# Layer 2 expert stage: seven of the late shared blocks moved in between the routed blocks

## The chip, the cores and the metric

The kernel runs on one core of one Trainium2 chip. The metric is the time of one execution in microseconds (us), measured on the device; the median of three runs of the kernel before is 2497.6 us (2495.45 to 2498.66).

## The reference

The program is four layers of attention and feed-forward on 2048 tokens (16 tiles of 128) of width 256, all float32. The change touches the feed-forward part of layer 2 alone: a mixture of experts with 32 routed experts and one shared expert. A token goes to its four best experts, and every token also goes through the shared one. In the reference:

```python
gu = jnp.einsum('ech,ehf->ecf', buf, w13)          # buf: each expert's tokens
g, u = jnp.split(gu, 2, axis=-1)
act = jax.nn.silu(g) * u
eo = jnp.einsum('eci,eih->ech', act, w2)
routed = jnp.zeros_like(x).at[tok].add(out_slots * flat_w[order][:, None])
shared = jax.nn.silu(x @ shared_gate_w) * (x @ shared_up_w) @ shared_down_w
out = residual + (routed + shared).reshape(B, S, Hd)
```

Here x is the normalized input, 256 wide, and the hidden width of an expert is 128. The result is added to the residual stream.

## The kernel before

The residual stream stays in SBUF as `const["x"]`, 128 partitions by 16 tiles by 256. The stage is `block_experts` (L517), called from `program` with a list, `work`, of blocks of 128 rows. There are two kinds.

A *routed* block is 128 rows of the table `xg` in device memory, in which the tokens have been sorted by expert; there are 96 of them, each with one expert. SP loads its rows into `xs` (four buffers, L576). A *shared* block is one tile of 128 tokens, which lies in SBUF already as `xn`; there are 16, one for each tile. Both take the same path through the engines: PE transposes the rows (L618), ACT copies them to SBUF as `xgT` with a scale for each channel (L670), PE multiplies with the gate and up weights (L625), ACT takes the silu of the gate (L677), DVE multiplies it with the up part (L702), PE transposes the product (L644), DVE copies it to SBUF (L718), PE multiplies with the down weights (L635). All experts' weights are in SBUF, the shared one as number 32. For a routed block PE's sequencer first reads the expert's number from a table (`which`, L602).

Then the kinds differ. The result of a routed block is copied by ACT into `ys` (L683) and written by SP to its rows of the table `y` in device memory (L581). The result of a shared block is added by DVE straight to `const["x"]` (L710).

When all routed results have landed in `y` (POOL waits for the four semaphores `y_out`), POOL gathers them back to the tokens: 64 indirect transfers, one for each of 16 tiles and four choices (L591), into a ring of `GR = 8` buffers `yg`. DVE waits until all shared blocks have been added (`shared_read`), and then adds each gathered tile, times its weight, to `const["x"]` (L733). Gather number i waits until addition i - 8 is through. When all engines are done the stage ends, and layer 3 begins with a normalization.

No planner orders this work. Every engine walks the list `work` in its order, in a software pipeline written out by hand: in step n PE does the transposes of block n + 1, the gate and up matmuls of block n, the down matmuls of block n - 2 and the second transpose of block n - 1. Hence the order of the list is the order on every engine. SP's queue holds routed blocks only: the load of routed block r waits for the transposes of routed block r - 4, and between the loads stand the writes, six blocks behind.

`block_experts` is also called for layer 0, with routed blocks alone; that call is not changed.

Of the kernel before, what the change touches and what calls it, by code (L numbers as in the profile page):

```python
# [23 lines left out]
NT = TOK // P  # L24
# [264 lines left out]
def router_tiles(kept, const, w_dram, E, bias_dram=None):  # L289

    tiles = {"w": kept.sb("rw", [P, KD, E]), "order": kept.sb("rorder", [P, E]), "count_up": kept.sb("rcount", [P, P]),
             "blocks_of": kept.sb("rblocks", [P, THR]), "in": kept.sem("r_in"), "n_in": 4 + (bias_dram is not None)}
    loads = [(tiles["w"][:, :, :], w_dram, tiles["in"]),
             (tiles["order"][:, :], const["order_dram"][:, 0:E], tiles["in"]),
             (tiles["count_up"][:, :], const["count_up_dram"], tiles["in"]),
             (tiles["blocks_of"][:, :], const["blocks_of_dram"], tiles["in"])]
    if bias_dram is not None:
        tiles["bias"] = kept.sb("rbias", [P, E])
        loads.append((tiles["bias"][:, :], bias_dram[0, :].partition_broadcast(P), tiles["in"]))
    return tiles, loads  # L300
# [1504 lines left out]
def project(nc, name, const, xT, w_dram):  # L1805

    with ExitStack() as ctx:
        sp = Space(nc, ctx, name)
        w = sp.sb("w", [P, KD, D])
        po = [sp.ps(f"po{i}", [P, 2, D]) for i in range(4)]  # L1810
        w_in = sp.sem("w_in")
        done = sp.sem("done")
        added = sp.sem("added")
        with nc.Block() as block:
            @block.sync
            def _(sync):
                sync.dma_start(w[:, :, :], w_dram).then_inc(w_in, 16)

            @block.tensor
            def _(pe):  # L1820
                pe.wait_ge(w_in, 16)
                for i in range(NT // 2):
                    if i >= 4:
                        pe.wait_ge(added, i - 3)
                    for t in (2 * i, 2 * i + 1):
                        for k in range(KD):
                            last = nc.tensor.matmul(po[i % 4][:, t % 2, :], xT[:, k, t * P:(t + 1) * P], w[:, k, :],
                                                    start=(k == 0), stop=(k == KD - 1))
                    last.then_inc(done, 1)

            @block.vector
            def _(dve):
                for i in range(NT // 2):
                    dve.wait_ge(done, i + 1)
                    nc.vector.tensor_tensor(const["x"][:, 2 * i:2 * i + 2, :], const["x"][:, 2 * i:2 * i + 2, :],
                                            po[i % 4][:, :, :], ALU.add).then_inc(added, 1)
# [7 lines left out]
NBLK = 2 * HB * QT  # L1844
# [460 lines left out]
def program(nc, a, out):  # L2305

    with ExitStack() as ctx:
# [13 lines left out]
        def slots(kept):  # L2321
            return (kept.sb("slot_d", [P, NT, 4], I32), kept.sb("slot", [P, NT, 4], I32), kept.sb("wt", [P, NT, 4]),
                    kept.sem("dispatched"), [kept.sem(f"y_out{i}") for i in range(4)])

        def sender(n_rows, slot_d, dispatched):

            return lambda i: dispatch_row(nc, xn, xg, n_rows, slot_d, i // 4, i % 4, dispatched)

        ALL_SENT = 16 * NT * 4
        with ExitStack() as layer:  # L2330
            E, I, NBLK = 16, 176, 80
# [18 lines left out]
            with ExitStack() as experts:  # L2350
# [4 lines left out]
                work = [("routed", b) for b in range(NBLK)]  # L2355
# [23 lines left out]
        with ExitStack() as layer:  # L2379
            E, NBLK = 32, 96  # L2380
            kept = Space(nc, layer, "l2")
            table = kept.sb("table", [1, NBLK], I32)
            slot_d, slot, wt, dispatched, y_out = slots(kept)
            w_loaded = kept.sem("w_loaded")
            o = kept.sb("o", [P, NT, D])
            fT = o[:, :, :].rearrange("p t d -> p (t d)").rearrange("p (k c) -> p k c", k=KD)
            tiles, loads = router_tiles(kept, const, a["L2_gate"], E)
            normalize(nc, "n2f", xn, const, xn, fT, 1e-6, True, a["L2_ffn_norm"], add_src=True, prefetch=loads)
            route_slots(nc, "r2", const, fT, tiles, E, 4, slot_d, slot, wt, cap=2 * TOK * 4 // E,
                        blocks=(table, NBLK))  # L2390
            wres = kept.sb("wres", [P, E + 1, 6 * P])
            resident = [(wres[:, e:e + 11, :], a["L2_resident"][:, e:e + 11, :], w_loaded) for e in range(0, E + 1, 11)]
            linear_attention(nc, "a2", const, xT, {k: a["L2_" + k] for k in ("wq", "wk", "wv")}, o, resident,
                             sender(NBLK * P, slot_d, dispatched))
            normalize(nc, "n2o", o, const, o, xT, 1e-6, True, a["L2_attn_norm"])
            project(nc, "p2", const, xT, a["L2_wo"])
            work = [("shared", t, E) for t in range(NT // 2)] + [("routed", b) for b in range(NBLK)] + \
                [("shared", t, E) for t in range(NT // 2, NT)]
            block_experts(nc, "e2", const, xn, wres, [(w_loaded, 16 * len(resident))], P, table, work, xg, y, slot, wt, 4,
                          a["L2_ffn_norm"], rows_in=(dispatched, ALL_SENT))  # L2400
        with ExitStack() as layer:
# [142 lines left out]
```

## Time and profile before

| | us |
|---|---|
| median of three runs | 2497.6 |
| profiled execution: time | 2506.14 |
| profiled execution: span, first to last instruction | 2504.3 |
| PE busy, share of the span | 1978.5 (79%) |
| DVE busy | 1347.0 (54%) |
| ACT busy | 1255.2 (50%) |
| POOL busy | 728.5 (29%) |

PE, DVE, ACT and POOL are the matmul, vector, scalar and gpsimd engines; PEld is PE's load of weights, SP the engine that issues most transfers, and an engine's name with a q is its sequencer. Busy time is a mean over the whole program; the stages have different limits, so the stage of the change has to be cut out of the trace by its times.

### The profile page before, as it was taken

The page shows a single profiled execution, that of the slowest core. Times are in us where ns is not written, and L with a number is a line of the kernel's source. Part 1 is how long each engine was busy: PE and PEld are TensorE (multiplying, and loading weights), DVE is VectorE, ACT ScalarE, POOL GpSimd, SP SyncE. Part 2 cuts the span into 40 slices and gives each one's busy share as a digit, 9 for nine tenths or more (in the row PEclk, how much of TensorE's full clock was granted, in tenths as well). Part 3 has the DMA queues.
Part 4 walks back from the last instruction along what each step waited for, and adds up shares of the span by engine and source line. Part 5 has one row for each costly group of instructions (what it writes and reads, how often), then busy time and mean ns, then how long its engine had stood idle before and what let it go on. Part 6 is the DMA issues. An engine that isn't in the chain of part 4 may idle for free. (4 is left out here: it accounts for less than half of the span.)

```text
span 2504.3 us, 39829 instructions
## 1 busy us (share of the span) xinstructions
PE 1978.5 (79%) x11560; PEld 1547.7 (62%) x11560; DVE 1347.0 (54%) x4434; ACT 1255.2 (50%) x3970; POOL 728.5 (29%) x571
## 2 busy tenths in 40 slices
PE   3698799976489999999998996475999324997787
PEld 3366566654268877877787875365788322665665
DVE  2677422245368777877786226455333446776144
ACT  1388533321467777777775212175477210887221
POOL 0234200045344434444441001172000541333045
PEclk7799999997599999999999997597899756999788
DMA  6411133334100000000000110160255320000644
GB/s 267 177 44 49 64 95 93 93 103 148 42 1 1 1 1 1 1 1 1 1 1 16 45 51 9 73 257 28 67 160 161 99 83 0 29 6 4 210 154 130
DMA packets 96050, 173.40 MB, mean 69 GB/s; under 512 B 18074, under 2 KB 73695, under 8 KB 94192
## 3 DMA queue, kind: packets, MB, share of 16 engines
q1 hardware_dynamic: 77424, 126.99, 15.0%
q0 software_dynamic: 18432, 44.05, 5.7%
q8 instruction: 95, 1.56, 0.3%
q14 instruction: 99, 0.81, 0.1%
HBM read 112.27 MB, written 65.01 MB: 71 GB/s over the span
## 5 line engine op out<-in xcount | busy, mean ns | idle before, releaser
L1499 ACT ACTIVATE a_s<-a_s,a_nmax 128x128 f32<-128x128 f32 (+1 forms) x512 | 226.5, 446 | 41.6 <-DVE a_nmax L1556 41.2
L950 POOL DMA_INDIRECT f_yg<-y,l_slot x128 | 127.1, 993 | 382.1 <-issue 365.1
L702 DVE TENSOR_TENSOR e_hid<-e_gate,e_pG 128x128 f32<-128x128 f32 (+1 forms) x192 | 59.3, 309 | 241.8 <-ACT e_gate L677 241.8
L1556 DVE CUSTOM_DVE_ANT_0 a_s<-a_ring,all_cmask 128x128 f32<-128x128 f32 (+1 forms) x512 | 157.7, 349 | 46.2 <-PE a_ring L1415 46.2
L2267 DVE SCALAR_TENSOR_TENSOR a_s<-a_s,a_rinv,a_g 128x128 f32<-128x128 f32 (+1 forms) x256 | 168.5, 699 | 4.5
L989 ACT ACTIVATE f_gate<-f_pg 128x512 f32<-128x512 f32 x60 | 35.9, 598 | 224.9 <-PE f_pg L868 224.9
L2248 DVE CUSTOM_DVE_ANT_0 a_s<-a_pS,all_cmask 128x128 f32<-128x128 f32 (+1 forms) x256 | 81.0, 353 | 121.5 <-PE a_pS L2049 121.5
L284 POOL DMA_INDIRECT xg<-late_xn,l_slot_d x128 | 127.4, 995 | 38.2 <-issue 38.2
L591 POOL DMA_INDIRECT e_yg<-y,l_slot x64 | 60.6, 946 | 266.5 <-SPq L565 246.6
L2078 PE MATMUL a_pout<-a1w_wo,a_oT 128*128 128x256 f32 x512 | 132.0, 380 | 2.7 <-ACT a_oT L2184 2.0
L1425 PE MATMUL a_ppT<-all_ident,a_s 128*128 128x128 f32 x768 | 131.4, 283 | 1.6 <-DVE a_pT L1571 0.8
L1976 POOL TENSOR_TENSOR a_src<-a_qk,a1w_cos 128x1280 f32<-128x1280 f32 x32 | 93.1, 2910 | 125.8 <-PE a_pt L2038 125.8
L1425 PEld LDWEIGHTS a_ppT<-all_ident,a_s 128*128 128x128 f32 x768 | 88.3, 142 | 66.1 <-issue 52.8
L1969 POOL TENSOR_TENSOR a_rsin<-a_qk,a1w_sin 128x640 f32<-128x640 f32 x32 | 49.8, 1555 | 266.3 <-ACT a_qk L2145 266.3
L1051 DVE TENSOR_TENSOR f_hid<-f_gate,f_pu 128x512 f32<-128x512 f32 x60 | 41.2, 687 | 157.9 <-PE f_pu L868 119.7
L2154 ACT ACTIVATE a_e<-a_qk,a_top 128x128 f32<-128x128 f32 x320 | 123.5, 390 | 0.0
L625 PE MATMUL e_pG<-l_wres,e_xgT 128*128 (+1 forms) x448 | 120.0, 391 | 1.8 <-ACT e_xgT L670 1.8
L894 PE MATMUL f_pout<-f_w,f_hid 128*128 128x256 f32 x480 | 113.9, 390 | 8.3 <-DVE f_hid L1051 8.3
L2038 PE MATMUL a_pt<-all_ident,a_src 128*128 128x128 f32 x640 | 99.3, 279 | 26.1 <-ACT a_tt L2165 23.4
L2173 ACT ACTIVATE a_s<-a_s,a_nmax 128x128 f32<-128x128 f32 (+1 forms) x256 | 113.3, 448 | 0.1
L625 PE MATMUL e_pG<-l0e_wres,e_xgT 128*128 x320 | 110.1, 467 | 0.1
L894 PEld LDWEIGHTS f_pout<-f_w,f_hid 128*128 128x128 f32 x480 | 93.4, 195 | 23.9 <-DVE f_hid L1051 9.9
(341 smaller groups left out, 5605.9 us busy)
## 6 DMA issues: line engine op xcount, KB each, us to landing
e_xs<-xg SPq DMA_DIRECT2D x176, 128.0 KB, 2.2
y<-e_ys SPq DMA_DIRECT2D x176, 128.0 KB, 1.7
l_wres<-in_L_resident SPq DMA_DIRECT2D x3, 4224.0 KB, 25.9
xg<-blank_zeros SPq DMA_DIRECT2D x4, 3072.0 KB, 20.2
s_w<-in_L_bank SPq DMA_DIRECT2D x32, 384.0 KB, 3.9
l0e_wres<-in_L_resident SPq DMA_DIRECT2D x4, 2432.0 KB, 17.0
f_w<-in_L_bank SPq DMA_DIRECT2D x16, 448.0 KB, 3.3
f_w<-in_L_shared SPq DMA_DIRECT2D x14, 448.0 KB, 3.8
```

The lines of the kernel that those rows point to most:

```text
L284: nc.gpsimd.indirect_dma_start(out=xg[:, :], out_offset=bass.IndirectOffsetOnAxis(ap=slot_d[:, t, j:j + 1], axis=0), in_=xn[:, t, :], in_o ...
L625: last = nc.tensor.matmul(pG[n % 2][:, 0:2 * I], xgT[n % 2][:, k, :], weights(n, k * 2 * I, (k + 1) * 2 * I), start=(k == 0), stop=(k == K ...
L894: last = nc.tensor.matmul(pout[t // 2][:, t % 2, :], hid[g][:, j * P:(j + 1) * P], w2, start=False, stop=False, skip_group_check=True)
L950: nc.gpsimd.indirect_dma_start(out=yg[i % GR][:, :], out_offset=None, in_=y, in_offset=bass.IndirectOffsetOnAxis(ap=slot[:, t, j:j + 1], a ...
L1425: last = nc.tensor.transpose(ppT[H % 2][:, i * P:(i + 1) * P], s[:, H % RING, i * P:(i + 1) * P], ident[:, :])
L1499: last = nc.scalar.activation(s[:, r, lo_:hi_], s[:, r, lo_:hi_], ACT.Exp, scale=-1.0, bias=nmax[:, r, t:t + 1], accum_out=rsum[hb % 2][:, ...
L1556: last = nc.vector.tensor_tensor_reduce(s[:, r, lo_:hi_], ring[H % QD][:, lo_:hi_], const["cmask"][:, lo_:hi_], op0=ALU.add, scale=-scale, ...
L2038: last = nc.tensor.transpose(pt[:, c * P:(c + 1) * P], src[:, kind, t, h, :], ident[:, :])
L2078: last = nc.tensor.matmul(pout[:, t, :], oT[H % 2][:, t * P:(t + 1) * P], wo[:, n % HKV * GQ + h, :], start=(h == 0 and t == 0), stop=(h = ...
L2154: last = nc.scalar.activation(e[:, t, h, :], qk[:, t, h, :], ACT.Exp, bias=top[:, at:at + 1], accum_out=total[:, at:at + 1])
L2173: last = nc.scalar.activation(s[j][:, lo:hi], s[j][:, lo:hi], ACT.Exp, scale=-1.0, bias=nmax[j][:, t:t + 1], accum_out=rsum[j][:, t:t + 1])
L2267: last = nc.vector.scalar_tensor_tensor(out=s[j][:, lo:hi], in0=s[j][:, lo:hi], scalar=rinv[j][:, t:t + 1], in1=g[H % 2][:, lo:hi], op0=AL ...
```

## The change

The list of work for layer 2 was: eight shared blocks, 96 routed blocks, eight shared blocks. It becomes: eight shared blocks, and then eight times a group of twelve routed blocks with one shared block behind them. So the first seven of the late shared blocks now stand after routed blocks 12, 24, ..., 84, and the eighth still stands behind the last routed block.

```diff
-            work = [("shared", t, E) for t in range(NT // 2)] + [("routed", b) for b in range(NBLK)] + \
-                [("shared", t, E) for t in range(NT // 2, NT)]
+            work = [("shared", t, E) for t in range(NT // 2)]
+            for t in range(NT // 2):
+                n = NBLK * 2 // NT
+                work += [("routed", b) for b in range(n * t, n * (t + 1))] + [("shared", NT // 2 + t, E)]
```

With NT = 16 and NBLK = 96, n is 12. In the list, numbered from 0, the last routed block was item 103 of 112 and becomes item 110; item 111 is a shared block before and after.

## Rows read from the trace of the kernel before

**Rows 1.** Windows: length, busy PE, PEld, DVE, ACT, POOL, then PEclk, DMA share, GB/s.
```profile
1788.60:1948.20 159.60, 159.43 (x865) 136.94 (x865) 51.33 (x197) 117.39 (x380) 0.00 (x0) 1.00 0.51 153
1948.20:1965.60 17.40, 16.17 (x86) 13.13 (x84) 7.61 (x28) 8.84 (x29) 7.38 (x8) 1.00 0.28 83
1965.60:2043.10 77.50, 0.00 (x0) 0.00 (x0) 30.81 (x65) 0.01 (x1) 53.19 (x57) 0.52 0.34 97
```

**Rows 2.** Waits of PE, 1788 to 1966: us in total, times, longest.
```profile
PE e_pY L635 <- DVE e_hT L718: 1.2, 2, 0.6
```

**Rows 3.** Timeline of PE: start us, length us; a block's first transposes.
```profile
1788.62 0.41 PE L618 MATMUL e_pX<-all_ident,e_xs 128*128 128x128 f32 x2
...
1797.55 0.38 PE L618 MATMUL e_pX<-all_ident,e_xs 128*128 128x128 f32 x2
...
1944.78 0.38 PE L618 MATMUL e_pX<-all_ident,e_xs 128*128 128x128 f32 x2
...
1946.59 0.38 PE L618 MATMUL e_pX<-all_ident,e_xs 128*128 128x128 f32 x2
...
1948.21 0.38 PE L618 MATMUL e_pX<-all_ident,late_xn 128*128 128x128 f32 x2
...
1959.59 0.38 PE L618 MATMUL e_pX<-all_ident,late_xn 128*128 128x128 f32 x2
```

**Rows 4.** Line L602: shortest, median, longest ns; first and last start.
```profile
L602 PEldq TENSOR_LOAD <-l_table x96: 295/300/312, 1787.8 to 1945.6; - x96
```

**Rows 5.** Timeline of POOL, the gathers.
```profile
1956.08 0.98 POOL L591 DMA_INDIRECT e_yg<-y,l_slot  x1 [246.63 <-SPq L565]
1957.37 0.96 POOL L591 DMA_INDIRECT e_yg<-y,l_slot  x1 [0.30 <-issue]
...
1964.89 0.95 POOL L591 DMA_INDIRECT e_yg<-y,l_slot  x1 [0.30 <-issue]
1966.83 0.94 POOL L591 DMA_INDIRECT e_yg<-y,l_slot  x1 [0.99 <-DVE all_x L733]
...
2035.59 0.95 POOL L591 DMA_INDIRECT e_yg<-y,l_slot  x1 [0.30 <-issue]
```

**Rows 6.** Gathers and additions over the span: shortest, median, longest ns.
```profile
L591 POOL DMA_INDIRECT e_yg<-y,l_slot x64: 942/946/980, 1956.1 to 2035.6; - x64
...
L733 DVE SCALAR_TENSOR_TENSOR all_x<-e_yg,l_wt,all_x x64: 476/485/486, 1966.1 to 2038.3; 128x256 f32<-128x256 f32 x64
```

**Rows 7.** Timeline: first instruction of ACT in the next stage.
```profile
2043.09 1.28 ACT L264 ACT_TABLE_LOAD   x1 [80.53 <-PEq L68]
```

**Rows 8.** Timeline, the last routed block's end; line L581, its first and last start.
```profile
1952.55 0.59 PE L635 MATMUL e_pY<-l_wres,e_hT 128*128 x2
1953.18 0.39 ACT L683 ACTIVATE e_ys<-e_pY 128x256 f32<-128x256 f32 x1 [0.15 <-PE e_pY L635]
...
L581 SPq DMA_DIRECT2D y<-e_ys x96: 319/319/1242, 1796.0 to 1953.6; - x96
```

**Rows 9.** Timeline of PE and DVE where the pipeline runs empty.
```profile
1962.59 0.29 DVE L702 TENSOR_TENSOR e_hid<-e_gate,e_pG 128x128 f32<-128x128 f32 x1 [0.59 <-ACT e_gate L677]
...
1963.13 0.28 DVE L718 COPY e_hT<-e_pH 128x128 f32<-128x128 f32 x1
1963.47 0.70 PE L635 MATMUL e_pY<-l_wres,e_hT 128*128 128x256 f32 x2 [0.60 <-DVE e_hT L718]
...
1964.88 0.70 PE L635 MATMUL e_pY<-l_wres,e_hT 128*128 128x256 f32 x2 [0.60 <-DVE e_hT L718]
...
1965.62 0.42 DVE L710 TENSOR_TENSOR all_x<-all_x,e_pY 128x256 f32<-128x256 f32 x1 [0.79 <-PE e_pY L635]
```

**Rows 10.** Timeline of DVE: the first addition that waits for its gather.
```profile
1969.58 0.48 DVE L733 SCALAR_TENSOR_TENSOR all_x<-e_yg,l_wt,all_x 128x256 f32<-128x256 f32 x1 [0.25 <-DMA e_yg<-y,l_slot]
```

**Rows 11.** Windows behind PE's end and of the next stage, columns as above.
```profile
1970.00:1975.00 5.00, 0.00 (x0) 0.00 (x0) 1.90 (x5) 0.00 (x0) 3.78 (x5) 0.50 0.37 105
...
2047.70:2059.20 11.50, 7.42 (x32) 6.38 (x32) 8.55 (x35) 5.15 (x11) 0.00 (x0) 0.57 0.34 110
```

## The prediction

> **What bounds the kernel now.** The change touches one stage, the expert stage of layer 2, so I first cut the span into the stretches of that stage [rows 1]. While the routed blocks run (1788.60 to 1948.20) PE is busy 159.43 of 159.60 us at granted clock 1.00: TensorE is the bound there, and no other engine is over 74%. From 1948.20 to 1965.60 the last eight shared blocks run out. From 1965.60 to 2043.10 PE does nothing for 77.5 us; POOL has 53.19 us and DVE 30.81 us. So the stage has two bounds in turn: PE, then the chain of gathers on POOL.
>
> The waits of PE come next: between 1788 and 1966 it waits for another engine twice, 1.2 us in all, and both are in the tail [rows 2]. A load that came late would stand here. So no routed block is late for its rows, and a shared block set between routed ones has no gap to fill.
>
> Then the pace. The first transposes of the first routed block are at 1788.62, those of the first late shared block at 1948.21, those of the last at 1959.59 [rows 3]. 96 routed blocks take 159.59 us, 1.662 each; seven shared ones 11.38 us, 1.626 each. The 0.036 of difference times 96 is 3.5 us. What a routed block has and a shared one has not is the read of its expert's number on PE's sequencer, 96 times 0.30 us [rows 4]; where the sequencer falls behind, the matmuls behind it come late.
>
> Last the gathers. POOL issues 64, one each 1.25 us (0.95 busy, 0.30 of issue) [rows 5, 6]. The first may start only when the last routed block's output has landed in y, at 1956.08; eight can be under way without an addition (GR = 8), and the additions on DVE wait for all sixteen shared blocks. So the first eight gathers are issued beside the shared blocks' work (1956.08 to 1964.89), the ninth waits for DVE and comes at 1966.83, 0.69 later than the step of 1.25 would have it, and the last comes at 2035.59 [rows 5]. DVE is no bound here: 64 additions of 0.485 us [rows 6] against steps of 1.25. The next stage starts at 2043.09, 7.50 after the last gather's start [rows 7].
>
> **The change, part by part.** *What stays.* The same 112 blocks run with the same instructions: nine matmuls, three or four ACT, two or three DVE each, and for a routed one a load and a write on SP. Seven of the eight late shared blocks move in front of the last routed blocks; by the diff one stays behind the 96th. The sum of PE's work is the same, so item 111 ends where it ends now.
>
> *SP's queue.* It holds only routed blocks' loads and writes, in the same order. A load of routed block r waits for the transposes of r-4; a shared block between gives it one block of 1.63 us more until use. Nothing is lost, and since PE waits for no load now, nothing gained. *ACT's and DVE's queues.* A shared block drops a 0.39 us copy on ACT [rows 8] and puts a 0.42 us addition on DVE. With it DVE has 0.29 + 0.42 + 0.28 = 0.99 us in a block of 1.63 [rows 9], and in the present shared run PE holds 1.626 with it: the cost is nothing, hidden behind PE's matmuls by some 0.6 us per block; without that cover it would be 0.42 us for each of seven blocks, 2.9 us. *POOL* has nothing until the end.
>
> *What is late next: the first gather.* Now the last routed block is item 103. Its down-projection starts at 1952.55, ACT's copy at 1953.18, SP's last write at 1953.6, the first gather at 1956.08: 3.53 us from down-projection to gather [rows 8]. After, the last routed block is item 110, whose down-projection stands second to last in the tail, at 1963.47 [rows 9]. There the pair of matmuls takes 0.70 against 0.59 (+0.11). Against that, item 109 is then routed and leaves no addition on DVE ahead of item 110's copy: that copy could start when the multiplication ends, 1962.88, instead of 1963.13 (-0.25). First gather: between 1963.47 + 3.53 - 0.25 = 1966.75 and 1963.47 + 3.53 + 0.11 = 1967.11; I take 1967.0, the upper side, because the row of the tail is the nearest. That is 10.9 later than 1956.08.
>
> *What is given back.* By then the last shared addition is through (1965.62 + 0.42 = 1966.04 [rows 9]), so no gather waits for it. Each addition starts some 2.75 us after its gather's start, as in the run now (1966.83, 1969.58) [rows 5, 10], and a gather needs only the addition eight before it, 10 us earlier. So the step is 1.25 throughout: 63 steps, 78.75 us, against 79.51 now (2035.59 - 1956.08), 0.76 less. The last gather comes at 1967.0 + 78.75 = 2045.75, against 2035.59: **+10.2 us**. The 7.50 to the next stage moves along.
>
> *Does the overlap itself cost anything now?* Beside the shared blocks' work the first step is 1.29 and the mean of seven 1.259 (8.81 / 7); beside the additions, from 1966.83 to 2035.59, 55 steps have a mean of 1.250 [rows 5]. In both places a gather is 0.942 to 0.980 us busy [rows 6]. So the eight gathers gain 0.06 by going alone, which the 63 steps have in them. The Trainium skill speaks against even that (page "SBUF — State Buffer", section "Who interferes with whom"): an instruction of VectorE with two inputs in SBUF and a GpSimd instruction that reads SBUF exclude each other for a whole instruction. Each addition here reads two SBUF tiles. By that rule eight more gathers would each lose an addition's length; the trace disagrees so far, as 56 gathers already run beside additions at 1.25.
>
> *PE's pace.* The trace has the switch from shared to routed once, so this is bounded from both sides. Below: if a shared block lets the sequencer catch up so that every routed block runs at the shared pace, -3.5 us. Above: behind the present switch the transposes of the first routed block are at 1788.62 and those of the sixth at 1797.55 [rows 3]: five steps in 8.93 us where 8.13 would do at 1.626, +0.8; seven more switches at that price are +5.6. I take 0: the number of table reads is the same, and 91 of the 96 steps are behind no switch. *TensorE's clock:* it is 0.50 from 1970 on, soon after PE stops, and 0.57 while the next stage begins [rows 11]. PE stops at 1965.6 in both orders and the pause only grows by 10, so the next stage begins at the low level either way: 0.
>
> **Sum.** 10.9 - 0.76 + 0 = +10.2 us. The profiled execution has a span of 2504.3 us and a time of 2506.14; with the change 2514.5 and 2516.3. The median of the runs, 2497.6, is 8.5 under the profiled time; the same difference on it gives **2507.8 us** (+0.41%).
>
> **The rivals.**
> *A, the forecast:* the gathers start later, 2507.8; with 0.3 for the first gather's start and 2 to 3 us between runs its own range is 2504.5 to 2511. Chance 0.75.
> *B, the switches cost:* PE pays 0.8 at each of seven more switches: +15.8, 2513.4. For it: the slow first steps. Against it: they may come from the start of SP's stream alone. 0.07.
> *C, the sequencer catches up:* routed blocks at shared pace, +6.7, 2504.3. For it: shared blocks need no table read. Against it: a routed step can be as short already, and it is single ones that are long: the last two are 1.81 (1944.78 to 1946.59) and 1.62 (to 1948.21) [rows 3]. 0.11, in some 0.07 of which the gain is larger or the tail shorter, so that it ends within 0.2%.
> *D, the other side, faster:* the table reads set the pace of the whole routed run, and spreading the shared blocks lets PE run blocks at the shortest step that the trace has, 1.41 us (1963.47 to 1964.88, in the tail, where no transposes and no gate matmuls stand between [rows 9]). 96 times (1.662 - 1.41) is 24.2 us of gain, less 10.2: 2483.6. It decides from 10.2 / 96 = 0.106 us per routed block. Against it: PE is 99.9% busy with the matmuls themselves [rows 1], and a full block at 1.63 has no idle time in it. 0.04.
> *E, the gathers slow down beside the additions:* one addition of 0.485 us on each of the eight gathers that now run before them, +3.9: 2511.7. Against it: steps of 1.25 beside additions. 0.03. The Trainium skill's rule on the shared port above is what speaks for it.
> *That the order does not do what it says* I exclude: each engine walks the one list.
>
> **How the numbers follow.** Two kernels of this length can be told apart from about 0.2%, 5 us. Slower by over that: A, B, E and 0.04 of C, 0.89. Within it: the other 0.07. Faster: D, 0.04. The range takes A, B and C's bound, and leaves out D and the ends: 2502.5 to 2513.5.
>
> **What would show it.** In the changed kernel's trace: the first gather at about 1967 and the last at about 2045.8, all 64 in steps of 1.25 with no wait for an addition; PE's end of the stage still near 1965.6; the write of the last routed block about 1964.5; the next stage near 2053.3; stages before and behind unchanged in length. Wrong would be: a routed run whose steps are shorter or longer by more than 0.04 per block, a gather step other than 1.25, or PE waiting for loads of x. The forecast fails if the stage ends under 5 us later.

## The result, and the profile after

The changed kernel takes 2510.5 us (median of 14 runs) where the kernel before takes 2496.7 (14 runs); the ratio is 1.0048, 95% interval 1.0037 to 1.0059, that is 12.0 us more (9.2 to 14.7). The ratio is estimated from all the runs and is not the quotient of the two medians, which lie 13.8 apart. A second set on another occasion gave 1.0038 (1.0024 to 1.0052), 9.5 us (6.0 to 13.0). The forecast was +10.2 us. The profiled execution has a span of 2511.3 us, 7.0 over the one before, and a time of 2513.13.

The stage of the change in windows, with the columns of [rows 1]; here I cut where PE's last block begins, where PE stops, and where the next stage starts:

```profile
1773.10:1788.60 15.50, 13.55 (x73) 11.21 (x74) 5.60 (x21) 9.04 (x28) 0.00 (x0) 1.00 0.14 42
1788.60:1957.00 168.40, 167.76 (x907) 142.91 (x906) 55.20 (x210) 121.24 (x394) 0.00 (x0) 1.00 0.47 143
1957.00:1964.30 7.30, 6.43 (x32) 4.78 (x30) 2.39 (x9) 3.92 (x13) 0.00 (x0) 1.00 0.25 82
1964.30:2052.40 88.10, 0.00 (x0) 0.00 (x0) 31.41 (x65) 0.00 (x0) 60.67 (x64) 0.51 0.34 97
```

PE is as busy as before and stops at 1964.3 (1965.6 in [rows 1]). The stretch in which PE has nothing grew from 77.5 to 88.1 us, and it holds all 64 gathers on POOL (57 before, one of them begun earlier). So the gathers that had been issued beside the shared blocks' work are now issued when PE has nothing left to do.

The pipeline running empty, in the timeline of PE, ACT, DVE and POOL. The first line is the down-projection of item 110, now the last routed block, the second its copy to `ys`, the third the down-projection of item 111:

```profile
1962.39 0.69 PE L635 MATMUL e_pY<-l_wres,e_hT 128*128 x2 [0.47 <-DVE e_hT L718]
1963.12 0.38 ACT L683 ACTIVATE e_ys<-e_pY 128x256 f32<-128x256 f32 x1 [0.89 <-PE e_pY L635]
...
1963.58 0.70 PE L635 MATMUL e_pY<-l_wres,e_hT 128*128 128x256 f32 x2 [0.38 <-DVE e_hT L718]
1964.32 0.42 DVE L710 TENSOR_TENSOR all_x<-all_x,e_pY 128x256 f32<-128x256 f32 x1 [0.79 <-PE e_pY L635]
...
1966.03 0.98 POOL L591 DMA_INDIRECT e_yg<-y,l_slot  x1 [256.30 <-SPq L565]
```

From item 110's down-projection to the first gather it is 3.64 us (3.53 before, [rows 8]). The first gather comes at 1966.03, 9.95 later than in [rows 5]. The last shared addition starts at 1964.32, so no gather finds a full ring: in POOL's timeline below, the gather behind the eighth comes 1.25 after it, where it came 1.94 after it in [rows 5].

```profile
1974.84 0.95 POOL L591 DMA_INDIRECT e_yg<-y,l_slot  x1 [0.30 <-issue]
1976.09 0.95 POOL L591 DMA_INDIRECT e_yg<-y,l_slot  x1 [0.30 <-issue]
...
2044.94 0.95 POOL L591 DMA_INDIRECT e_yg<-y,l_slot  x1 [0.30 <-issue]
```

The last gather comes at 2044.94, against 2035.59 in [rows 5]: 9.35 later. The next stage moves with it, 7.50 behind as before [rows 7]:

```profile
2052.44 1.28 ACT L264 ACT_TABLE_LOAD   x1 [88.93 <-PEq L68]
```

Layer 3 then took 458.9 us to the end of the span, where it had taken 461.2; why the runs show more than this profile is taken up below.

### The profile page after: what moved, and what is told of

The parts are those of the page before. It is cut to its first block and busy times, and to the rows that moved or that the text cites. A ratio compares the mean times of both kernels' runs of the same rounds, so it can differ in the third digit from the quotient of the medians.

```text
span 2511.3 us, 39827 instructions
## 1 busy us (share of the span) xinstructions
PE 1974.2 (79%) x11558; PEld 1546.5 (62%) x11560; DVE 1348.3 (54%) x4434; ACT 1254.3 (50%) x3970; POOL 727.9 (29%) x571
## 5 line engine op out<-in xcount | busy, mean ns | idle before, releaser
L625 PE MATMUL e_pG<-l_wres,e_xgT 128*128 (+1 forms) x448 | 117.5, 385 | 1.8 <-ACT e_xgT L670 1.8
L625 PE MATMUL e_pG<-l0e_wres,e_xgT 128*128 x320 | 110.1, 467 | 0.1
```

The costliest lines, as they stand in the source:

```text
L625: last = nc.tensor.matmul(pG[n % 2][:, 0:2 * I], xgT[n % 2][:, k, :], weights(n, k * 2 * I, (k + 1) * 2 * I), start=(k == 0), stop=(k == K ...
```

## The experiments

The ratios of times are against the kernel before on the same chip; where I give the length of the stage, it is from the first transposes of the stage's first block to ACT's first instruction of the next stage. It is 269.9 us in the first profile of the kernel before (1773.16 to 2043.09):

```profile
1773.16 0.63 PE L618 MATMUL e_pX<-all_ident,late_xn 128*128 128x128 f32 x4 [1.45 <-PEq L68]
```

A stage can be compared only with one that begins alike. In its first 15.5 us the granted clock of TensorE was 0.78, a mean over its two levels (0.50 and 1.00), in the first profile of the kernel before and in those of none_behind, four_behind, late14_gr20 and fixed_again; it was 1.00 in all other profiles. In the second profile of the kernel before (before_again) it was 1.00, and the stage took 267.5 us. So a stage with the lower start is held against 269.9, one with the upper start against 267.5.

```profile
1770.00:1786.00 16.00, 13.92 (x75) 11.56 (x76) 5.70 (x21) 9.41 (x29) 0.00 (x0) 1.00 0.15 41
```

Theory 1: the head start of the gathers is the number of blocks behind the last routed block. Theory 2, the rival: mixing the two kinds costs PE, at each switch from shared to routed.

**None behind the last routed block, and nothing mixed** (none_behind).

```diff
-            work = [("shared", t, E) for t in range(NT // 2)] + [("routed", b) for b in range(NBLK)] + \
-                [("shared", t, E) for t in range(NT // 2, NT)]
+            work = [("shared", t, E) for t in range(NT)] + [("routed", b) for b in range(NBLK)]
```

> All sixteen shared blocks stand in front of the 96 routed ones, so no block is mixed in and none stands behind the last routed block. Theory 1 (the first gather waits for the last routed block, and every block that stands behind that one is a head start): the last routed block is the last item, its down-projection comes at about 1964.9, the first gather 3.5 us later at 1968.4, 64 gathers in steps of 1.25 end at 2047.1: 11.6 us over the kernel before. Theory 2 (the loss comes from the mixing, since PE pays at each switch from shared to routed): there is one switch, as in the kernel before, and PE's sum is the same: 0.

Measured: ratio 1.0036 (1.0023 to 1.0050), 9.0 us more (5.7 to 12.5). First block, first and last gather, next stage:

```profile
1770.07 0.63 PE L618 MATMUL e_pX<-all_ident,late_xn 128*128 128x128 f32 x4 [1.45 <-PEq L68]
...
1965.06 0.98 POOL L591 DMA_INDIRECT e_yg<-y,l_slot  x1 [258.66 <-SPq L565]
...
2043.90 0.95 POOL L591 DMA_INDIRECT e_yg<-y,l_slot  x1 [0.30 <-issue]
...
2051.40 1.28 ACT L264 ACT_TABLE_LOAD   x1 [89.14 <-PEq L68]
```

The stage takes 281.3 us, 11.4 more than with the same lower start before, where theory 1 had 11.6. Nothing is mixed here, there is one switch as before, and yet the loss is as large as that of the change: theory 2 as the main cause falls.

**Four behind** (four_behind): `range(12)` in front and `range(12, NT)` behind.

> Twelve shared blocks in front, 96 routed, four shared behind; nothing mixed. Theory 1: the head start shrinks by four blocks of 1.63 us, first gather at 1962.6, no wait of the ninth gather for an addition (it comes at 1972.6, the additions begin at 1966): last gather at 2041.3, 5.8 us over the kernel before, half of what none behind costs. Theory 2: 0.

Measured: 1.0014 (1.0000 to 1.0029), 3.5 us more (0 to 7.2). First block and next stage:

```profile
1768.98 0.63 PE L618 MATMUL e_pX<-all_ident,late_xn 128*128 128x128 f32 x4 [1.45 <-PEq L68]
...
2044.64 1.28 ACT L264 ACT_TABLE_LOAD   x1 [86.33 <-PEq L68]
```

275.7 us from the lower start, 5.7 more, against 5.8 expected: half of the head start, half of the loss.

**Mixed, but eight behind as before** (spread_front). The lines that take the place of the list:

```diff
+            work = [("shared", t, E) for t in range(2)]
+            for t in range(8):
+                work += [("routed", b) for b in range(12 * t, 12 * (t + 1))] + [("shared", 2 + t, E)] * (t < 6)
+            work += [("shared", t, E) for t in range(NT // 2, NT)]
```

> Two shared blocks in front, six of the front ones mixed in behind routed blocks 12, 24, ..., 72, and eight shared blocks behind the last routed block as in the kernel before. Theory 1: first and last gather where they are in the kernel before, and what is left is the price of six more switches on PE, at 0.2 to 0.45 us each as the trace of the changed kernel has them: 1 to 3 us over the kernel before. Theory 2: six sevenths of the measured 12 us, some 10.

Measured: 0.9998 (0.9984 to 1.0012), -0.5 us (-4.0 to 3.0). Six switches more, and no loss that the times can show; the 10 us of theory 2 are far outside. First block and next stage, 269.3 us apart:

```profile
1768.86 0.63 PE L618 MATMUL e_pX<-all_ident,late_xn 128*128 128x128 f32 x4 [1.45 <-PEq L68]
...
2038.13 1.28 ACT L264 ACT_TABLE_LOAD   x1 [80.80 <-PEq L68]
```

This profile has the upper start, so the stage is 1.75 us longer than before (267.5), inside the 1 to 3 us expected. Most of that is the switches: against late14_gr8 below, which has the same two blocks in front, no mixing and the same start, PE's last down-projection comes 1.5 us later, counted from the first block (190.8 against 189.3), some 0.24 for each of six switches.

**Fourteen behind, with a ring of 8 and of 20** (late14_gr8, late14_gr20): `range(2)` in front and `range(2, NT)` behind; for the second also:

```diff
-    XR, YR, GR = 4, 4, 8
+    XR, YR, GR = 4, 4, 20 if rows_in and wcol_dram is not None else 8
```

> Two shared blocks in front, 96 routed, fourteen behind, and the ring of 8 gather buffers as in the kernel before. Theory 1 with the ring as the second gate: the first gather comes 10 us earlier, but the ninth must wait for the first addition, which waits for the last shared block; so the ninth and the last gather come where they do in the kernel before, and the time is the same (0, within 2 us). Rival: every block behind the last routed one is worth its 1.63 us whatever the ring: 9.8 us faster, as with the ring of 20.

> Two shared blocks in front, 96 routed, fourteen shared behind, and a ring of 20 gather buffers in place of 8, so that no gather waits for an addition while the shared blocks run. Theory 1: six more blocks of head start, first gather at 1946.3 in place of 1956.1, 63 steps of 1.25, last gather at 2025.1 in place of 2035.6: 10.4 us under the kernel before. Theory 2: 0. Against theory 1 would also speak a PE that waits at the start of the routed blocks, as only two shared blocks cover the first loads of rows (up to 2 us).

With the ring of 8: ratio 1.0005 (0.9994 to 1.0016), 1.2 us (-1.5 to 4.0). First block, first and ninth gather, next stage:

```profile
1768.41 0.63 PE L618 MATMUL e_pX<-all_ident,late_xn 128*128 128x128 f32 x4 [1.45 <-PEq L68]
...
1940.07 0.98 POOL L591 DMA_INDIRECT e_yg<-y,l_slot  x1 [232.61 <-SPq L565]
...
1959.68 0.94 POOL L591 DMA_INDIRECT e_yg<-y,l_slot  x1 [9.86 <-DVE all_x L733]
...
2035.95 1.28 ACT L264 ACT_TABLE_LOAD   x1 [80.54 <-PEq L68]
```

Counted from the first block, the first gather comes at 171.7 us, 8.9 earlier than in the second profile of the kernel before, which has the same upper start (1770.13 to 1950.68, 180.6), but the ninth then waits 9.86 us for DVE: for the first addition, which waits for the last shared block. The stage takes 267.5 us, as long as in the second profile of the kernel before (below). A longer head start is worth nothing behind a ring of eight. With the ring of 20: 0.9966 (0.9951 to 0.9981), 8.5 us less (4.7 to 12.2):

```profile
1768.17 0.63 PE L618 MATMUL e_pX<-all_ident,late_xn 128*128 128x128 f32 x4 [1.45 <-PEq L68]
...
1941.10 0.98 POOL L591 DMA_INDIRECT e_yg<-y,l_slot  x1 [236.50 <-SPq L565]
...
2021.94 0.95 POOL L591 DMA_INDIRECT e_yg<-y,l_slot  x1 [0.30 <-issue]
...
2029.52 1.28 ACT L264 ACT_TABLE_LOAD   x1 [72.36 <-PEq L68]
```

261.4 us from the lower start, 8.6 less than before; 10.4 had been expected. The first gather is where it was expected, counted from the first block (172.9 against 182.9 in the kernel before), but the 63 steps take 80.84 us instead of 78.75. What is missing is in four gathers (the next expectation counts five) beside the burst of 19 additions with which DVE catches up. DVE's line of that burst, and POOL's timeline there:

```profile
1960.67 7.61 DVE L733 SCALAR_TENSOR_TENSOR all_x<-e_yg,l_wt,all_x 128x256 f32<-128x256 f32 x19
...
1959.92 0.94 POOL L591 DMA_INDIRECT e_yg<-y,l_slot  x1 [0.30 <-issue]
1961.17 1.20 POOL L591 DMA_INDIRECT e_yg<-y,l_slot  x1 [0.30 <-issue]
1962.68 0.94 POOL L591 DMA_INDIRECT e_yg<-y,l_slot  x1 [0.30 <-issue]
1963.92 1.22 POOL L591 DMA_INDIRECT e_yg<-y,l_slot  x1 [0.30 <-issue]
1965.44 1.28 POOL L591 DMA_INDIRECT e_yg<-y,l_slot  x1 [0.30 <-issue]
1967.03 2.07 POOL L591 DMA_INDIRECT e_yg<-y,l_slot  x1 [0.31 <-DVE all_x L733]
1969.41 0.95 POOL L591 DMA_INDIRECT e_yg<-y,l_slot  x1 [0.30 <-issue]
```

Elsewhere a gather is 0.95 us; of the six that begin during the burst (1960.67 to 1968.28) or run into it, four are 1.20, 1.22, 1.28 and 2.07.

**The same, with ten additions between the shared blocks** (late14_paced). The order of the list and the ring are those of late14_gr20; `add_gathered(i)` is the wait and the addition of L731 to L735, made a function. The edit of DVE's loop, cut where dots stand:

```diff
+                    if gathers and n >= N - 8:
+                        i = n - (N - 8)
+                        dve.wait_ge(shared_read, added[gathers[i][0]])
+                        add_gathered(i)
...
-                for i, (t, j) in enumerate(gathers):
+                for i in range(10 if gathers else 0, len(gathers)):
+                    add_gathered(i)
```

> Fourteen shared blocks behind the routed ones and a ring of 20, as in the run before that, but ten of the additions on DVE stand one by one between the last shared blocks instead of in one burst behind them. In that run five gathers that went beside the burst of 19 additions were longer (0.95 us each elsewhere, 1.20 to 2.07 there), 2.0 us in all. If the burst is what lengthened them, all steps are 1.25 here, the last gather comes 78.8 us after the first, and the stage takes 259.4 us where it took 261.5: 10.5 us under the kernel before. If it is the depth of the ring or the transfers themselves, the long steps stay: 8.5 under. Against both: with up to 1.47 us of work in a block of 1.63, DVE could hold PE up.

Measured: 0.9956 (0.9943 to 0.9969), 11.0 us less (7.7 to 14.2), the lowest ratio of all kernels here, though its interval overlaps that of late14_gr20. First block and next stage, 258.7 us apart:

```profile
1769.96 0.63 PE L618 MATMUL e_pX<-all_ident,late_xn 128*128 128x128 f32 x4 [1.45 <-PEq L68]
...
2028.61 1.28 ACT L264 ACT_TABLE_LOAD   x1 [71.73 <-PEq L68]
```

The 63 steps take 79.78 us: half of the 2.09 us has gone, four gathers are still 1.10 to 1.24 long, and the expected 78.8 was missed. Three of the four began while a single addition was under way, the fourth within a run of six. So with fewer additions in a row less time was lost; what lengthens a gather is not isolated. The stage itself gained little: this profile has the upper start, so it is 8.9 under the 267.5 of the kernel before, where late14_gr20 was 8.6 under from the lower start. The steps are 1.06 us shorter in all, but the first gather, set off for the start, comes some 0.7 later. That pacing makes the kernel faster is thus not shown; the 2.1 us that were expected of it did not come.

**The changed kernel and the kernel before once more** (after_again, before_again), for second profiles.

> The changed kernel once more, for a second profile. In its first profile the stage took 9.4 us more than before, while the runs differed by 12.0; its stage began with TensorE at full clock (granted 1.00 from 1773.0 to 1788.6) where the kernel before had 0.78, which gave it some 2.3 us in the first blocks. If that was chance, this profile begins at the lower clock, and the stage takes 270.0 + 10.2 + 1.5 (switches) = 281.7 us; if the order of the blocks brings it, the start is fast again and the stage takes 279.4. By the runs: 9 to 15 us over the kernel before.

> The kernel before once more, for a second profile: the stage takes 270 us if it begins at the lower clock, some 2.3 us less if it does not; the stages of layer 3 behind it differ from those of the first profile by several us in either direction, as they already do between the profiles taken.

First block and next stage, first of the kernel before, then of the changed one:

```profile
1770.13 0.63 PE L618 MATMUL e_pX<-all_ident,late_xn 128*128 128x128 f32 x4 [1.45 <-PEq L68]
...
2037.65 1.28 ACT L264 ACT_TABLE_LOAD   x1 [80.50 <-PEq L68]
```

```profile
1770.88 0.63 PE L618 MATMUL e_pX<-all_ident,late_xn 128*128 128x128 f32 x4 [1.45 <-PEq L68]
...
2050.09 1.28 ACT L264 ACT_TABLE_LOAD   x1 [88.85 <-PEq L68]
```

The stages are 267.5 and 279.2 us long, 11.7 apart, and both executions began with TensorE at its upper level (granted clock 1.00 from 1770 to 1786 in both). The kernel before can do that too, and with the changed order fixed_again (below) begins at the lower level; so the order does not bring the start at the upper level, and that the two first profiles differed in it was chance. By its own expectation the 279.2 of the changed kernel would have spoken for the order; the profile of the kernel before is what decides.

**Without the reads of the expert table** (fixed_expert and fixed_again with the changed order, fixed_before with the order before): a routed block uses expert b // 3.

```diff
-                        expert[n] = pe.value_load(table[0:1, b:b + 1], min_val=0, max_val=wres.shape[1] - 1)
+                        expert[n] = (pe.value_load(table[0:1, b:b + 1], min_val=0, max_val=wres.shape[1] - 1)
+                                     if wcol_dram is None else b // 3)
```

> The changed kernel without the reads of the expert table on PE's sequencer in this stage: block b uses expert b // 3, so the routed part of the result is not the reference's; the number and shape of all other instructions is the same. If the long steps of routed blocks, the one four or five blocks behind each shared block among them, come from these reads, all steps are 1.63 and the stage is some 5 us shorter than in the changed kernel (5.1 us over 1.626 per step are left in its trace): 6 to 7 us over the kernel before. If they come from the loads of rows or anything else, the long steps stay and so does the time: 12 over.

> The kernel before without the reads of the expert table in this stage (block b uses expert b // 3, so the routed part of the result is not the reference's). Together with the changed kernel without them, whose stage took 274.2 us from a fast start, this prices the switches: if the reads make all of the 1.5 us by which the changed order cost PE more than I had said, the stages of these two differ by the gathers alone, 10.2 to 10.5 us, so that this one takes 263.8 us from a fast start (266.1 from a slow one); if a switch costs PE in another way, by 11.7: 262.5. In time: 3.5 us under the kernel before.

> The changed kernel without the reads of the expert table once more (block b uses expert b // 3, so the routed part is not the reference's). Its stage was 5.1 us shorter than with the reads, yet its time was not: layer 3 behind it took 460.6 us where the changed kernel had 455.7. If that was the variation that layer 3 shows between executions, the time is now 6 to 7 us over the kernel before; if the other numbers in the data make layer 3 longer, or the later or earlier start does, it is 11 again and the router and attention of layer 3 again take 3.6 and 1.8 us more than in the changed kernel.

First block and next stage, with the order before (fixed_before) and with the changed order (fixed_expert), both begun at the upper level:

```profile
1767.91 0.63 PE L619 MATMUL e_pX<-all_ident,late_xn 128*128 128x128 f32 x4 [1.45 <-PEq L68]
...
2031.86 1.28 ACT L264 ACT_TABLE_LOAD   x1 [80.51 <-PEq L68]
```

```profile
1770.90 0.63 PE L619 MATMUL e_pX<-all_ident,late_xn 128*128 128x128 f32 x4 [1.45 <-PEq L68]
...
2044.97 1.28 ACT L264 ACT_TABLE_LOAD   x1 [88.85 <-PEq L68]
```

264.0 and 274.1 us: 3.6 and 5.1 less than with the reads (267.5 and 279.2), and 10.1 apart. With each read go the register operations on its number in PE's sequencer, one of 0.15 us behind it (L602) and three of 0.05 us at the matmuls (L625, L635); loads of rows, matmuls and all other work are as many as before. So the reads together with these operations make the long steps of routed blocks, and the switches cost more only by way of them; the read alone was not tried. The second profile with the changed order (fixed_again) takes 276.3 us from the lower start, 2.3 more than fixed_expert from the upper one. In time the matter is less clean. The order before without reads: 0.9996 (0.9982 to 1.0009), -1.0 us (-4.5 to 2.2), where 3.5 less was expected; the changed order without reads: 1.0044 (1.0027 to 1.0060) in the first set, 11.0 us, and 1.0024 (1.0011 to 1.0037) in the second, 6.0 us. The second is what the stage says, the first is higher; it is one and the same kernel and the intervals (6.7 to 15.0 and 2.7 to 9.2) overlap, so times of this many runs don't resolve a term of 4 us, and the finding rests on the stages.

## Why the prediction was right, step by step

**The gathers start later: right in mechanism, 1.0 off in the profile.** I had the first gather at 1967.0; it came at 1966.03. The way from the last routed down-projection to the gather was 3.64 us, 0.11 over the 3.53 that I had, as my upper bound said. The rest is in when item 110's down-projection came: 1962.39, not 1963.47. Its 1.08 us are three terms, read from the first transposes of item 8, the first routed block, and of item 111, the last block; in [rows 3] they are at 1788.62 and 1959.59, after the change here:

```profile
1786.27 0.41 PE L618 MATMUL e_pX<-all_ident,e_xs 128*128 128x128 f32 x2
...
1958.73 0.38 PE L618 MATMUL e_pX<-all_ident,late_xn 128*128 128x128 f32 x2
```

- *The start, -2.35, chance.* From 1773.10 to 1788.60 the granted clock was 1.00 in the profile after (first line of the windows above). In the first profile before it was 0.78:

```profile
1773.10:1788.60 15.50, 13.64 (x60) 11.22 (x61) 4.17 (x16) 8.13 (x24) 0.00 (x0) 0.78 0.12 34
```

  The second profiles show both orders with a start at 1.00. I had a term for TensorE's clock behind the stage, 0, and none for its beginning.

- *PE's pace, +1.49: the term that I took as 0.* PE's transposes behind the first switch, in the timeline (start and length; the first line is the shared block):

```profile
1806.65 0.38 PE L618 MATMUL e_pX<-all_ident,late_xn 128*128 128x128 f32 x2
1808.28 0.38 PE L618 MATMUL e_pX<-all_ident,e_xs 128*128 128x128 f32 x2
1809.90 0.38 PE L618 MATMUL e_pX<-all_ident,e_xs 128*128 128x128 f32 x2
1811.58 0.38 PE L618 MATMUL e_pX<-all_ident,e_xs 128*128 128x128 f32 x2
1813.24 0.38 PE L618 MATMUL e_pX<-all_ident,e_xs 128*128 128x128 f32 x2
1815.11 0.41 PE L618 MATMUL e_pX<-all_ident,e_xs 128*128 128x128 f32 x2
1816.84 0.38 PE L618 MATMUL e_pX<-all_ident,e_xs 128*128 128x128 f32 x2
```

  The steps are 1.63, 1.62, 1.68, 1.66, 1.87, 1.73. The fifth of them is long, and long steps stand four or five blocks behind the other shared blocks too. In all, the way from item 8 to item 111 is 172.46 us instead of 170.97; in the second profiles it is 1.46 more. My bounds were -3.5 and +5.6, so the value lies between them, on the side of rival B, at a quarter of its price. Without the table reads the two orders differ by 10.1 us, which is my sum of 10.2 without this term; that is the test of it.

- *The tail, -0.22.* Item 110's down-projection comes 3.66 us behind item 111's first transposes instead of 3.88. The next step of the emptying pipeline is shorter as well, 1.19 (1962.39 to 1963.58) where [rows 9] has 1.41: with routed blocks there, DVE has no shared addition to make ahead of the copy that PE waits for. I had counted this for one block as a lower bound, -0.25, and the longer way to the gather as an upper one, +0.11. Both came, and I had taken neither.

**What is given back: right.** No gather waits for an addition, and the 63 steps took 78.91 us where I had 78.75. In the profile the last gather is 9.35 later instead of 10.2, the lucky start included; between the two profiles that start alike the stage is 11.7 longer, which is 10.2 and the 1.5 of PE's pace, while the smaller terms cancel. The intervals of both sets of runs hold 10.2 and 11.7 alike, so the times could not show the term that was missed; only the stage does.

**The rivals.** B has the right sign and a quarter of the size (spread_front and the runs without reads). The slow first steps that spoke for it, five in 8.93 us, take 8.12 without the reads in fixed_before (1780.97 to 1789.09), so they do not come from the start of SP's stream, as I had thought possible. C has the wrong sign: the shared blocks don't let the sequencer catch up in the mean. D falls: with the table reads, the mean step between routed blocks was 1.66 to 1.68 in every order, and without them 1.625. E does not happen in the changed kernel, where the additions come one by one and nearly all begin 0.2 to 0.35 us after a gather has begun; the one longest gather, 1.04 us, began within two additions in a row. Longer gathers do stand beside the burst. The Trainium skill's rule that I set against the trace there (page "SBUF — State Buffer", section "Who interferes with whom") says that an instruction of VectorE with two inputs in SBUF and a GpSimd instruction that reads SBUF contend for an exclusive lock, and that the order of issue decides which of them is held up. The gathers lengthened in the burst agree with that; those of 0.95 us within it do not by themselves, nor do the additions of the changed kernel, which begin beside a gather and are all 0.483 to 0.486 us long; no run here isolates it.

**Time against stage.** The stage says 11.7, two sets of runs say 12.0 (9.2 to 14.7) and 9.5 (6.0 to 13.0), and the first profile's span says 7.0. The span carries the chance at the start (-2.35) and layer 3, and the profiled execution of the kernel before, 2506.14 us, was longer than each of its 14 runs (the longest 2505.12). Behind the stage the kernel before took 461.2 and 463.8 us in its two profiles, the changed one 458.9 and 455.7. So a single span can't tell effects of 5 us here, and the median of some ten runs only just; the stage can be read to some tenths once its start is matched. A later begin of layer 3 does not make it shorter, as these four might suggest: it took 455.6 us in late14_paced, where it began earliest (2028.61), and 460.6 and 461.9 in the two runs without table reads that have the changed order. The other numbers in the data are not the reason for these two by themselves either, since fixed_before, with the same numbers, took 457.0. What varies in layer 3 stays open.

## What to carry to other kernels

Work that hides a chain is best counted where the chain can start: here it was the blocks behind the last routed one that were worth some 1.4 us each (11.4 for eight, 5.7 for four, 8.6 for six more), and mixing them into a stretch in which PE had no gap bought nothing and cost 1.5 us. A head start ends at the next gate, so look for the ring or the semaphore that closes it before giving it more; fourteen blocks behind with a ring of eight gave 0, with a ring of twenty 8.6 us of the stage. When a stage begins or a layer follows at a clock that differs between executions, compare the stage between profiles that start alike, and not the spans.

## What the runs showed of the hardware that was not expected

- The same kernel begins this stage at either level of TensorE's clock: in one profile of the kernel before the granted clock was 0.78 in the first 15.5 us (0.50 from 1775 to 1780), in the other 1.00, and PE was as fast as in the changed kernel. The price is 2.3 to 2.4 us (269.9 against 267.5 us of stage, 276.3 against 274.1 without the reads). What decides it is not shown.
- A read of an expert's number by PE's sequencer, 0.30 us each, costs together with its register operations 0.04 us per block in an unbroken run of routed blocks (3.6 us in 96) and 0.05 in the mixed order (5.1 us), though PE's matmuls run on beside it.
- A gather's 0.95 us on POOL became 1.20 to 2.07 us for four gathers beside 19 additions of DVE in a row (late14_gr20), while 64 gathers with additions one by one had a median of 0.95 and a longest of 1.04 in the changed kernel.
